# Per-subject linear layer with residual: the programs of ScalarE, VectorE and SyncE written out without loops, and the subject numbers read eight at a time

### Which function is being tuned?

```python
def reference(x, itok_B_0_7, L0_cond_weights):      # x (128,128,1024) f32, subjects (128,) i32, weights (8,128,128) f32
    w = L0_cond_weights[itok_B_0_7]
    return x + jnp.einsum('bct,bcd->bdt', x, w)
```

### What does the change do?

The loops over laps in the programs of VectorE, ScalarE and SyncE become Python loops, so that each instruction stands in the program once for every tile, with constant addresses and constant values to wait for; TensorE keeps its loop. VectorE clamps the whole `subject_row` to 0 .. 7 with one instruction, after waiting for it ahead of the weights. The subject numbers are then read for four tiles (eight numbers) at a time into registers, without the check of their range that `value_load` did, and `pick` uses the registers.

```diff
         @block.sync
-            with sp.Fori(1, LAPS) as lap:
-                for place in range(PAIR_SLOTS):
-                    sp.wait_ge(x_out[place], lap * DMA_INC)
-                    load(lap * PAIR_SLOTS + place, place)
+            for pair in range(PAIRS):
+                lap, place = divmod(pair, PAIR_SLOTS)
+                if lap:
+                    sp.wait_ge(x_out[place], lap * DMA_INC)
+                elif place >= LOADS_AHEAD:
+                    sp.wait_ge(x_in[place - LOADS_AHEAD], DMA_INC)
+                sp.dma_start(x_ring[:, place * PAIR:(place + 1) * PAIR, :, :], x_of_pair[pair]).then_inc(x_in[place], DMA_INC)
...
         @block.vector
-            def pick(tile, slot):
-
-                for a, half in enumerate((LOW, HIGH)):
-                    subject = dve.value_load(subject_row[0:1, bass.ds(tile * 2 + a, 1)], min_val=0, max_val=S - 1)
+            def subjects_of(tile):
+
+                _, numbers = nc.values_load_multi_w_load_instructions(
+                    subject_row[0:1, tile * 2:(tile + PICK_AHEAD) * 2], engines=(mybir.EngineType.DVE,), min_val=0,
+                    max_val=S - 1, skip_runtime_bounds_check_because="DVE has clamped subject_row to 0 .. S - 1")
+                return numbers
+
+            def pick(slot, numbers):
+
+                for subject, half in zip(numbers, (LOW, HIGH)):
                     done = dve.tensor_copy(weight_ring[half, slot, :, :], weight_bank[half, bass.ds(subject, 1), :, :])
                 return done
...
             dve.sem_inc(summed, PRODUCTS)
+            dve.wait_ge(subjects_in, DMA_INC)
+            dve.tensor_scalar(subject_row[0:1, :], subject_row[0:1, :], 0, S - 1, mybir.AluOpType.max,
+                              mybir.AluOpType.min).then_inc(clamped, 1)
             dve.wait_ge(weights_in, DMA_INC)
...
-            dve.wait_ge(subjects_in, DMA_INC)
+            dve.wait_ge(clamped, 1)
+            numbers = subjects_of(0)
             for tile in range(PICK_AHEAD):
-                pick(tile, tile).then_inc(picked, 1)
-
-
-            with dve.Fori(0, LAPS) as lap:
-                for slot in range(SLOTS):
-                    sums(lap * SLOTS + slot, slot)
-                    pick(lap * SLOTS + (slot + PICK_AHEAD), (slot + PICK_AHEAD) % SLOTS)
-            for slot in range(REST):
-                sums(LAPS * SLOTS + slot, slot)
+                pick(tile, numbers[tile * 2:tile * 2 + 2]).then_inc(picked, 1)
+
+
+            for tile in range(TILES):
+                sums(tile, tile % SLOTS)
+                ahead = tile + PICK_AHEAD
+                if ahead < TILES:
+                    if ahead % PICK_AHEAD == 0:
+                        numbers = subjects_of(ahead)
+                    own = ahead % PICK_AHEAD * 2
+                    pick(ahead % SLOTS, numbers[own:own + 2])
...
         @block.scalar
-            with act.Fori(0, LAPS) as lap:
...
+            for tile in range(TILES):
+                slot = tile % SLOTS
                 place, j = divmod(slot, PAIR)
-                cross(LAPS * SLOTS + slot, slot)
...
+                cross(tile, slot)
+                if tile in SINGLE:
+                    whole(tile)
+                    act.dma_start(out_of_pair[tile // PAIR, :, j, :], x_ring[:, slot, :, :]).then_inc(x_out[place], DMA_INC)
+                elif j == PAIR - 1:
+                    whole(tile)
+                    act.dma_start(out_of_pair[tile // PAIR], x_ring[:, place * PAIR:(place + 1) * PAIR, :, :]).then_inc(
+                        x_out[place], DMA_INC)
```

More of the change, by code:

```diff
@@ L35, in subject_residual_kernel @@
     BANKS = T // PSUM_BANK_COLS
+    SINGLE = range(TILES - REST, TILES)
     LOW, HIGH = slice(0, H), slice(H, C)
@@ L57, in subject_residual_kernel @@
         subjects_in = ctx.enter_context(nc.semaphore("subjects_in"))
+        clamped = ctx.enter_context(nc.semaphore("clamped"))
         weights_in = ctx.enter_context(nc.semaphore("weights_in"))
@@ L79, in _ @@
         def _(sp):
-            def load(pair, place):
-                sp.dma_start(x_ring[:, place * PAIR:(place + 1) * PAIR, :, :],
-                             x_of_pair[bass.ds(pair, 1)]).then_inc(x_in[place], DMA_INC)
             sp.dma_start(weight_halves[:, :, :, :],
                          weights.rearrange("(i a) (h r) d -> (a h) i (r d)", a=2, r=R)).then_inc(weights_in, DMA_INC)
-            for place in range(PAIR_SLOTS):
-                if place >= LOADS_AHEAD:
-                    sp.wait_ge(x_in[place - LOADS_AHEAD], DMA_INC)
-                load(place, place)
-            with sp.Fori(1, LAPS) as lap:
-                for place in range(PAIR_SLOTS):
-                    sp.wait_ge(x_out[place], lap * DMA_INC)
-                    load(lap * PAIR_SLOTS + place, place)
-            for place in range(REST // PAIR):
-                sp.wait_ge(x_out[place], LAPS * DMA_INC)
-                load(LAPS * PAIR_SLOTS + place, place)
+            for pair in range(PAIRS):
[3 more added lines that the diff above has]
+                elif place >= LOADS_AHEAD:
+                    sp.wait_ge(x_in[place - LOADS_AHEAD], DMA_INC)
+                sp.dma_start(x_ring[:, place * PAIR:(place + 1) * PAIR, :, :], x_of_pair[pair]).then_inc(x_in[place], DMA_INC)
         @block.gpsimd
@@ L180, in _ @@
             bank(HIGH, HIGH, ODDS).then_inc(bank_high, 1)
-            with act.Fori(0, LAPS) as lap:
[L182 to L190, removed]
-                place, j = divmod(slot, PAIR)
-                cross(LAPS * SLOTS + slot, slot)
-                whole(LAPS * SLOTS + slot)
-                act.dma_start(out_of_pair[LAPS * PAIR_SLOTS + place, :, j, :],
-                              x_ring[:, slot, :, :]).then_inc(x_out[place], DMA_INC)
+            for tile in range(TILES):
+                slot = tile % SLOTS
+                place, j = divmod(slot, PAIR)
+                cross(tile, slot)
[6 more added lines that the diff above has]
+                        x_out[place], DMA_INC)
             for place in reversed(range(PAIR_SLOTS)):
```

### Where does the old version spend its time?

The page is one execution under the profiler, slowest core; times in us unless marked ns, Lnnn a source line. Parts: engine busy times, 40 slices in busy tenths (PEclk is TensorE's granted clock), DMA queues, the critical chain, the costliest instruction groups (busy, mean ns, idle before and its releaser), DMA issues.

```text
span 323.2 us, 3584 instructions
## 1 busy us (share of the span) xinstructions
PE 244.7 (76%) x1024; PEld 113.0 (35%) x1024; DVE 196.1 (61%) x261; ACT 132.3 (41%) x131; POOL 0.8 (0%) x7
## 2 busy tenths in 40 slices
PE   0599999788868787666996869868668768698640
PEld 0244444343434333333442334434324323344320
DVE  3278888863766755577184773737765547736360
ACT  4045646632434434244152442424443424424240
POOL 1000000000000000000000000000000000000000
PEclk9999999997989999999697998979999979989785
DMA  8999999999999999999999999999999999999994
GB/s 285 422 420 396 431 424 427 428 424 431 426 428 431 423 431 427 425 431 425 431 429 424 431 426 427 432 423 431 427 425 431 425 430 429 424 431 424 428 430 196
DMA packets 17975, 134.80 MB, mean 417 GB/s; under 512 B 1073, under 2 KB 1586, under 8 KB 1586
## 3 DMA queue, kind: packets, MB, share of 16 engines
q1 hardware_dynamic: 9232, 67.64, 50.0%
q10 hardware_dynamic: 8738, 67.11, 49.1%
HBM read 67.63 MB, written 67.11 MB: 417 GB/s over the span
## 4 chain that ended last, share of the span: by engine, by line
DMA 62%; PE 27%; DVEq 2%; DVE 2%; issue 2%; ACT 1%; ACTq 0%; SPq 0%
DMA out<-x_ring 40%; PE product L211 27%; DMA x_ring<-x 21%; DVEq L123 2%; DMA weight_halves<-weights 1%; DVE x_ring L132 1%; DVE x_ring L131 0%; DVEq L44 0%; ACT weight_bank L160 0%; DVE weight_ring L124 0%; ACT x_ring L169 0%; DVE weight_bank L117 0%; DVEq L124 0%; ACTq L187 0%; SPq L81 0%
## 5 line engine op out<-in xcount | busy, mean ns | idle before, releaser
L211 PE MATMUL product<-x_ring,weight_ring 64*128 64x512 f32 x1024 | 244.7, 632 | 66.3 <-DMA x_ring<-x 49.5
L211 PEld LDWEIGHTS product<-x_ring,weight_ring 64*128 64x128 f32 x1024 | 113.0, 200 | 197.2 <-issue 140.1
L131 DVE TENSOR_TENSOR x_ring<-product,x_ring 64x1024 f32<-64x1024 f32 x64 | 77.9, 1217 | 104.3 <-PE product L211 104.3
L168 ACT COPY x_ring<-product 64x1024 f32<-64x1024 f32 x64 | 64.5, 1008 | 176.3 <-PE product L211 176.3
L132 DVE TENSOR_TENSOR x_ring<-product,x_ring 64x1024 f32<-64x1024 f32 x64 | 78.6, 1228 | 0.8
L169 ACT COPY x_ring<-product 64x1024 f32<-64x1024 f32 x64 | 64.2, 1003 | 0.8
L124 DVE COPY weight_ring<-weight_bank 64x256 f32 x128 | 36.9, 288 | 7.1 <-issue 4.3
L111 DVE COPY weight_bank<-weight_halves 64x1024 f32<-64x1024 f32 x2 | 1.4, 688 | 4.8 <-DMA weight_halves<-weights 4.8
L160 ACT COPY weight_bank<-weight_halves 64x1024 f32<-64x1024 f32 x2 | 2.2, 1123 | 2.3 <-DMA weight_halves<-weights 2.3
L160 ACT ACT_TABLE_LOAD x1 | 1.3, 1283 | 1.4 <-PEq L229 1.4
L117 DVE TENSOR_TENSOR weight_bank<-weight_bank,eye 64x512 f32<-64x512 f32 x2 | 1.4, 687 | 0.3 <-ACT weight_bank L160 0.2
## 6 DMA issues: line engine op xcount, KB each, us to landing
x_ring<-x SPq DMA_DIRECT2D x32, 2048.0 KB, 17.2
out<-x_ring ACTq DMA_DIRECT2D x30, 2048.0 KB, 31.2
out<-x_ring ACTq DMA_DIRECT2D x4, 1024.0 KB, 12.2
weight_halves<-weights SPq DMA_DIRECT2D x1, 512.0 KB, 4.2
subject_row<-subjects ACTq DMA_DIRECT2D x1, 0.5 KB
```

Of the source, the lines that this page charges most:

```text
L131: dve.tensor_tensor(x_ring[LOW, slot, 0, :], low[LOW, :], x_ring[LOW, slot, 0, :], add)
L168: act.copy(x_ring[LOW, slot, 1, :], low[HIGH, :])
L211: last = pe.matmul(product[slot % PRODUCTS][a][:, cols], weight_ring[half, slot, r, :], x_ring[half, slot, r, cols], start=r == 0, stop=r ...
```

### How long did it take before?

| what | value |
|---|---|
| time, median of 3 (range) | 324.39 us (323.96 to 324.61) |
| the profiled execution's own time | 325.0 us |
| its span in the profile | 323.2 us |
| DMA traffic | 134.80 MB, mean 417 GB/s |
| TensorE matmul busy | 244.7 us (76%) |
| VectorE busy | 196.1 us (61%) |
| ScalarE busy | 132.3 us (41%) |
| median load of 2 MB, issue to landing | 17.2 us |
| median store of 2 MB, issue to landing | 31.2 us |
| chain that ended last | DMA 62%, PE 27%, DVE and its sequencer 4% |

### What was predicted before the run?

The prediction took the kernel to be bound by its DMA transfers. With 0 us for steady part and end and likeliest 0.1 us gained at the start, 324.39 us became 324.3 us, range 323.1 to 325.4 us.

### What happened to the run time?

About level: a run takes 0.22% less time than it did.

The changed kernel takes 323.90 us (median of 10, 323.40 to 324.27); the kernel before took 324.56 us (median of 10) beside it. The ratio is 0.9978, 95% interval 0.9971 to 0.9986: 0.7 us less. The forecast was 324.3 us, 0.1 us less than the 324.39 us it started from.

The account below looks back on a forecast made before the run.

Parts of the forecast that it names:

- Bound by transfers, bytes unchanged: Whole kernel: sixteen DMA engines busy throughout at 428 GB/s; the 134.80 MB of x and out, unchanged, take 315 of 324 us.
- Steady part, 0 us: Between VectorE's adds: removing register arithmetic, range checks and branches only makes stores slightly earlier in a full queue, 0 us.
- The end, 0 us: Between the last load's landing and the last store: matmuls set the pace and nothing is picked, so 0 us.
- The start, 0.2 us later, then 0.1 us of gain from the gap between 18 and 30 us: Before the first matmul: eight reads and four copies take 3.8 us, not 3.6; an earlier first store returns at most 0.6 us.
- The strongest way to the slower side: At the start: eight reads at 0.55 us each, 4.4 us in all, first store about 2 us later, time 325.3 us.

### Why was the prediction nearly right in its number and wrong in its reasons?

The main cause of the measured 0.7 us (324.56 to 323.90 us) is, by the evidence here, that the changed program executes 715 fewer instructions (2,869 instead of 3,584), and that executed instructions slow the packets of one DMA engine by about 1 ns each; this slowed engine ends last before the change and so sets the end. With 2,401 instructions that do nothing added on idle GpSimd, the changed kernel went from a ratio to the kernel before of 0.9978 to 1.0047, or 2.2 us, 0.9 ns each. With 601 it went to 0.9989, 0.4 us, 0.6 ns each, a difference within the intervals. At 0.6 to 0.9 ns, 715 instructions are 0.4 to 0.7 us of the 0.7 us measured. That instructions cost time this way is shown by the 2,401; that the 715 removed carry the gain is worked out from these prices. A rival is left in the size: the removed ones are largely VectorE's reads, checks and register steps, and the traces put 1.7 ns of slowdown on each of the 715, 1.0 ns on each of the 2,401.

The number came close because the whole effect was small: 0.1 us of gain was forecast and 0.7 us measured, and the range of 2.3 us holds both. The more likely side was named wrongly: a time within 0.2% of the kernel before had a chance of 0.53, faster by over 0.2%, where the measured 0.22% lies (interval 0.14% to 0.29%), had 0.27.

**Bound by transfers, bytes unchanged.** This held: 428 GB/s in the steady part before and after.

**Steady part, 0 us.** This is the step that failed. It counted "register arithmetic, range checks and branches" only as delays of stores in a full queue. In that sense nothing changed, with 428 GB/s in both kernels. But all sixteen DMA engines are busy until 318 us, most of them end within 1 us of each other, and the kernel ends with the last one. What slows that one engine is on the path in every stretch of the run, however idle the engine is that executes the instruction. The trace shows it as packets of 8,192 bytes that take 310 to 349 ns instead of 309; from 38 us on these excesses add up to 4.11 us in the kernel before and to 2.86 us in the kernel after, and the last engine's lag behind the first on the last store fell from 3.8 to 2.7 us.

**The end, 0 us.** The forecast read the window from 302 to 311 us, where the matmuls of the last tiles run, and not the 5 us after 317 us, where the rate falls from 401 to 229, 98, 33 and 25 GB/s. The gain lies there. The matmuls do not pace it: with the start put off by four copies, the changed kernel had the last matmuls as slow as before the change (8.85 us) and the whole gain.

**The start, 0.2 us later, then 0.1 us of gain from the gap between 18 and 30 us.** Mis-sized and without effect. Eight numbers took 0.83 us, not 2.4 us, because one instruction reads them all, and the first matmul started 1.42 us earlier. With the early start alone, in the kernel before, the time was 324.74 us, ratio 1.0003. With the start put off to 12.31 us, in the changed kernel, it was 323.83 us, ratio 0.9978. Bytes that move earlier in the first 30 us did not help, as one engine's lag set the end.

**The strongest way to the slower side**, eight reads at 0.55 us each and a first store 2 us later, did not come, and would not have cost its 1 us: the kernel before with 64 empty instructions at VectorE's start had its first matmul 2.1 us later, at 14.18 us, and took 324.66 us, ratio 0.9999. A danger that was not forecast did show: without loops, but with each number read and checked, the kernel took 325.94 us (ratio 1.0043), though it executes 348 instructions fewer than the kernel before. It has 8 packets of instructions on q14 instead of 3. Four times a packet behind such a fetch took 839 to 908 ns instead of 309, and the lag of its engine grew by 0.8 to 0.9 us. That engine is another than the slowed one: it ended last, at 323.3 us, and the slowed one at 321.9 us, near the 322.2 us of the kernel before. So the end is set by the later of two engines, one that loses time by instructions executed and one that loses it by instructions fetched. In the changed kernel, with five fetches, they end at 320.7 and 320.6 us: the slowed engine is still the last, and by these ends one more fetch on the other would have cost time (an estimate). Writing the loops out removes instructions executed and adds instructions fetched; reading eight at a time cuts both. The Trainium skill (Runtime: NRT & Kernel Launch, section Instruction fetch mechanics) says that the sequencer streams its program through a DMA queue of its own and that the cost is mostly hidden. It was not hidden here from the DMA engine that carries the packet, and in the kernel of 325.94 us not from the time.

Open: by what path an instruction reaches a DMA engine. The Trainium skill (NOTIFIC — the notification-queue block, opening paragraph) says that instruction tracing writes timestamped records of 16 bytes into rings in memory. Whether these records are what slows the engine, and so whether the gain would be there in a run that records nothing, no run here shows. Also open is which kinds of instructions slow it more, and why the changed kernel with two and with four copies put ahead of the start, with the same steady program, have slowdowns of 3.43 and 2.71 us.

### What carries over to other kernels?

When all DMA engines are busy to the end, look at the last 5 us in windows of 1 us: a rate of about 27 GB/s is one engine of sixteen, and then the kernel's time is that engine's, not the mean of all. In such a kernel instructions on idle engines were not free (0.9 ns each for 2,401 of them here), nor were instruction fetches (0.8 to 0.9 us of lag each for VectorE's); count both before writing loops out, and apart, as here they held up different engines. A gap early in the trace that closes is no proof of a gain: put the start back alone and time it.

### What did the runs show of the hardware?

- A read of eight numbers from SBUF into registers by one instruction of VectorE took 0.60 us at the shortest and 0.83 us at the start, a read of one number 0.30 us at the shortest.
- From 38 us on, packets of 8 KB were slowed by 1 to 39 ns (nearly all by under 26) on one of the sixteen DMA engines, apart from a few packets; with waits, register steps and branches added on idle GpSimd, from 174 to 397 instructions in 20 us, the sum of it rose from 0.17 to 0.44 us, 1.2 ns for each one added.
- An instruction fetch on q14 after 30 us was a packet of 8,192 bytes, of 309 ns in all but one case (367 ns). The next packet on its engine took 836 to 938 ns behind the fetches put down to VectorE and 416 to 555 ns behind those put down to ScalarE, by how many instructions each had executed by then.
